# Moving the attentions' preparations and the output store into neighbouring stages, and regrouping the work of a wide attention

## What was changed

The blocks that prepared the three attentions are gone. The narrow ones now start their loads at the head of the attention itself, VectorE clears only the parts of `lanes` and `v_pad` that are not written otherwise, after its first statistics, and ScalarE scales the query weights. The wide attention's weights are loaded during the feed-forward ahead of it (on four semaphores that outlive the stages), GpSimd makes the distances at its start, and VectorE makes the ALiBi rows of two heads ahead of each of the first 8 pairs. The norm of batch 1 moved ahead of the loop, later ones one batch ahead. The store is part of the last stage, one DMA for each batch as it is finished. The loop of the wide attention is written out: products stand two and two together, scores of tile 0 follow the q projection, and v takes one product in every pair. Semaphores are now taken from a pool by number. Not shown: that bookkeeping, two waits in the narrow attention, and removed lines that the kernel above shows.

```diff
-def store(nc, G, out):
...
-def adapters_ffn(nc, G, tag):
+def adapters_ffn(nc, G, tag, load_ahead=None):
...
         with nc.Block() as block:
+            @block.sync
+            def _(sp):
+                if load_ahead:
+                    load_ahead(sp)
...
+                if out is not None:
+                    for b in range(B):
+                        here = slice(b * TB, (b + 1) * TB)
+                        sp.wait_ge(s.z_taken, TB * (b + 1))
+                        sp.dma_start(out.rearrange("b (t p) d -> p (b t) d", p=P)[:, here, :], G.x[:, here, :]).then_inc(s.stored, 16)
+                    sp.wait_ge(s.stored, 16 * B)
...
-        s = semaphores(nc, "nw_loaded lanes_cleared lanes_set")
...
+    s = semaphores(nc, "nw_loaded nw_scaled v_cleared v_set lanes_set")
+    loaded = 16 * len(loads)
+    def load(sp):
+        for to, of in loads:
+            sp.dma_start(to, of).then_inc(s.nw_loaded, 16)
+    def scale_queries(act):
+        act.wait_ge(s.nw_loaded, loaded)
+        for w in (G.nw, G.nb):
+            act.activation(w[:, 0:D], w[:, 0:D], ACT.Copy, scale=scale).then_inc(s.nw_scaled, 1)
+    def clear_values(eng):
+        for i in range(2):
+            eng.memset(G.v_pad[i][:, :, W8 + 1:], 0.0).then_inc(s.v_cleared, 1)
+        for i in range(2):
+            eng.memset(G.v_pad[i][:, :, W8], 1.0).then_inc(s.v_set, 1)
+    def clear_lanes(eng):
+        for lanes in G.lanes:
+            eng.memset(lanes[:, 0, :, SHIFT:], 0.0).then_inc(s.lanes_set, 1)
+            eng.memset(lanes[:, 1, :, SHIFT + 3:], 0.0).then_inc(s.lanes_set, 1)
+            eng.memset(lanes[:, 1, :, SHIFT:SHIFT + 3], 1.0).then_inc(s.lanes_set, 1)
+    return s, loaded, load, scale_queries, clear_values, clear_lanes
+def narrow_attention(nc, G, k, tag, own):
...
                 rest = slice(FIRST, PB)
+                load(sp)
+                sp.wait_ge(made.lanes_set, 3 * len(G.lanes))
                 turn_lanes(0)
...
+                    if j == 0:
+                        pe.wait_ge(made.nw_loaded, loaded)
+                        pe.wait_ge(made.nw_scaled, 1)
                     if j == 1:
...
                     normalise(0, t)
+                clear_lanes(dve)
+                clear_values(dve)
                 dve.wait_ge(s.xn_ready, TB)
                 N.aggregate(dve, do)
...
                         normalise(0, t)
+                scale_queries(act)
                 copy_xnT(0, sa[0][:])
...
-        s = semaphores(nc, "ww_loaded distance_ready alibi_ready")
...
+    s = semaphores(nc, "distance_ready alibi_ready")
+    distance = G.alibi[:, H - 1, :]
+    def load(sp):
+        for n, sem in zip(("Wq", "Wk", "Wv"), (inbound.wq_loaded, inbound.wk_loaded, inbound.wv_loaded)):
+            sp.dma_start(G.ww[n][:], inp["L2_attn_" + n]).then_inc(sem, 16)
+        sp.dma_start(G.wwo[:], inp["L2_attn_Wo"].rearrange("(c p) d -> p c d", p=P)).then_inc(inbound.wo_loaded, 16)
+        sp.dma_start(G.wbo[:], row_layout(inp["L2_attn_bo"])).then_inc(inbound.wo_loaded, 16)
+    def make_distance(pool):
+        pool.iota(distance, pattern=[[-1, L]], base=(TB - 1) * P, channel_multiplier=1,
+                  allow_small_or_imprecise_dtypes=True).then_inc(s.distance_ready, 1)
+        pool.wait_ge(s.distance_ready, 1)
+        pool.affine_select(out=distance, in_=distance, compare_op=ALU.is_ge, fill=-1e30,
+                           base=(TB - 1) * P, pattern=[[-1, L]], channel_multiplier=1).then_inc(s.distance_ready, 1)
+    def make_alibi(dve, h):
+        if h == 0:
+            dve.wait_ge(s.distance_ready, 2)
+        dve.tensor_scalar(G.alibi[:, h, :], distance, float(slopes[h]), None, ALU.mult).then_inc(s.alibi_ready, 1)
+        dve.wait_ge(s.alibi_ready, h + 1)
+    return s, load, make_distance, make_alibi
+def wide_attention(nc, G, tag, own):
...
-                    jp, r = divmod(g - LAG - 2, PB)
+                    before = g - LAG - 2
+                    jp, r = divmod(before, PB)
                     if g:
                         pe.wait_ge(s.k_ready, g)
-                    if g >= LAG + 2:
+                    if before == -1:
+                        pe.wait_ge(s.xnT_ready, 2)
+                    if before >= 0:
+                        pe.wait_ge(s.v_copied, min(before + 1, 2 * TB * (B - 1)))
                         if r == 1 and jp:
                             pe.wait_ge(s.x_added, jp)
-                        if r == 3 and jp + 1 < B:
-                            pe.wait_ge(s.xnT_ready, jp + 2)
-                        if r >= 4 and jp + 1 < B:
-                            pe.wait_ge(s.v_copied, 2 * TB * jp + 2 * (r - 4) + 2)
                     if j and pair == 0:
                         pe.wait_ge(s.xnT_ready, j + 1)
...
                 def v_product(n):
+                    j, r = divmod(n, PB)
+                    pe.wait_ge(s.k_ready, n + LAG + 2)
+                    pe.wait_ge(s.xnT_ready, j + 2)
+                    if r == 1 and j:
+                        pe.wait_ge(s.x_added, j)
+                    if r == 5 and j + 2 < B:
+                        pe.wait_ge(s.xnT_ready, j + 3)
                     t, half = n % (2 * TB) // 2, n % 2
...
                 def norm_T(j):
                     pe.wait_ge(s.xn_ready, TB * (j + 2))
-                    if j >= 0:
-                        pe.wait_ge(s.k_ready, PB * j + 3 + LAG + 2)
+                    if j == 0:
+                        pe.wait_ge(s.k_ready, LAG + 1)
+                    if j > 0:
+                        pe.wait_ge(s.k_ready, PB * (j - 1) + 5 + LAG + 2)
                     for t in range(TB):
                         last = pe.transpose(misc[:, t * P:(t + 1) * P], N.xn[:, t, :], G.ident[:])
                     last.then_inc(s.xnT_psum, 1)
                 norm_T(-1)
                 pe.wait_ge(s.xnT_ready, 1)
+                pe.wait_ge(inbound.wq_loaded, 16)
+                pe.wait_ge(inbound.wk_loaded, 16)
                 for g in range(LAG + 1):
                     project_q(g)
                     project_k(g)
+                    if g == 0:
+                        pe.wait_ge(inbound.wv_loaded, 16)
                     for n in range(2 * TB):
                         if n // len(spare) == g:
                             first_v_product(n)
                     if g < LAG:
                         for t in range(TB):
                             scores(g, t)
+                norm_T(0)
                 pe.wait_ge(s.v_first, 2 * TB)
+                pe.wait_ge(inbound.wo_loaded, 32)
                 for g in range(PAIRS):
                     j, r = divmod(g, PB)
-                    for i in range(TB):
...
+                    ahead, further = g + LAG < PAIRS, g + LAG + 1 < PAIRS
+                    by_keys(g, 0)
+                    if further:
+                        project_q(g + LAG + 1)
+                    if ahead:
+                        scores(g + LAG, 0)
+                    if g:
+                        products(g - 1, TB - 1)
+                    products(g, 0)
+                    if ahead:
+                        scores(g + LAG, 1)
+                    by_keys(g, 1)
+                    if further:
+                        project_k(g + LAG + 1)
+                    by_keys(g, 2)
+                    if r == 1 and j:
+                        out_T(j - 1)
+                    if r == 5 and j + 2 < B:
+                        norm_T(j + 1)
+                    if ahead:
+                        scores(g + LAG, 2)
+                    products(g, 1)
+                    products(g, 2)
+                    if ahead:
+                        scores(g + LAG, 3)
+                    by_keys(g, 3)
+                    if g:
+                        output(g - 1)
+                    if j + 1 < B:
+                        v_product(g)
                 products(PAIRS - 1, TB - 1)
...
                 def bias_and_maximum(g, t):
+                    if g < PB and t == 0:
+                        for a in range(2):
+                            make_alibi(dve, 2 * g + a)
                     if g >= NF and t == 0:
...
                 normalise(0)
+                statistics(1)
+                N.aggregate(dve, do)
                 for g in range(LAG + 1):
                     copy_k(g)
+                    if g == 0:
+                        normalise(1)
                     if g < LAG:
                         for t in range(TB):
                             bias_and_maximum(g, t)
@@ -2738,32 +2797,42 @@
                     normalise_probs(0, t)
                 for g in range(PAIRS):
                     j, r = divmod(g, PB)
-                    for i in range(TB):
...
+                    ahead = g + LAG < PAIRS
+                    if g + 1 < PAIRS:
+                        invert(g + 1)
+                        normalise_probs(g + 1, 0)
+                        normalise_probs(g + 1, 1)
+                    if ahead:
+                        bias_and_maximum(g + LAG, 0)
```

(171 more changed lines are left out.)

5 lines of the change are left out of this document (2 added, 3 removed).

## The program it belongs to

```python
def _L1_attn_ref(x, Wq, bq, Wk, bk, Wv, bv, Wo, bo):          # 16 heads of 8; layer 3's is akin, with two softmaxes
    q = _rope(split_heads(x @ Wq + bq)); k = _rope(split_heads(x @ Wk + bk)); v = split_heads(x @ Wv + bv)
    probs = softmax(einsum('bhqd,bhkd->bhqk', q, k) / sqrt(8))
    return einsum('bhqk,bhkd->bhqd', probs, v) ... @ Wo + bo

def _L2_attn_ref(x, Wq, Wk, Wv, Wo, bo):                       # the wide one: 16 heads of 64, causal, ALiBi
    q, k, v = x @ Wq, x @ Wk, x @ Wv                           # 128 -> 1024 each
    bias = slope[:, None, None] * (pos[:, None] - pos[None, :])
    scores = einsum('bihd,bjhd->bhij', q, k) * 64 ** -0.5 + bias[None]
    attn = softmax(where(causal, scores, -1e30))
    return einsum('bhij,bjhd->bihd', attn, v).reshape(b, n, 1024) @ Wo + bo

x = x + 0.5 * _L2_ffn_ref(layernorm(x), ...)                   # adapters, folded to one matrix
x = x + _L2_attn_ref(layernorm(x), ...)
x = x + 0.5 * _L2_ffn_ref(layernorm(x), ...)
x = x + 0.5 * _L3_ffn_ref(layernorm(x), ...)                   # linear experts, top 2 of 8
x = x + _L3_attn_ref(layernorm(x), ...)
x = x + 0.5 * _L3_ffn_ref(layernorm(x), ...)
```

## The kernel as it stood

| | before |
|---|---|
| device time, median of 3 | 2966.94 us (2966.19 to 2968.7) |
| the profiled execution | 2966.22 us, span 2964.5 us |
| PE busy | 2356.5 us (79%) |
| DVE busy | 2009.4 us (68%) |
| ACT busy | 1861.4 us (63%) |
| POOL busy | 974.5 us (33%) |

### Profiler output for the unedited kernel

How to read it: one execution, slowest core, us unless ns; L and a number is a source line. 1 busy time by engine, 2 the same in 40 slices (tenths; PEclk the granted TensorE clock), 3 DMA queues, 4 the chain that set the end, 5 groups by cost and what they waited for, 6 DMA issues and landing times. The chain is left out here.

```text
span 2964.5 us, 44016 instructions
## 1 busy us (share of the span) xinstructions
PE 2356.5 (79%) x13097; PEld 1220.5 (41%) x13097; DVE 2009.4 (68%) x5780; ACT 1861.4 (63%) x4759; POOL 974.5 (33%) x1296
## 2 busy tenths in 40 slices
PE   4647484738888878499999999997858888888887
PEld 4425453512222246244444444444524444444452
DVE  4616633759899947566666666665568999998854
ACT  2124223327777763377777777776539999999964
POOL 2553275344353332400000000003644444444436
PEclk8778596559999985799999999999769999999979
DMA  6330232023223200000000000000011111111001
GB/s 173 78 53 1 89 69 39 0 42 75 53 49 77 51 8 1 30 1 1 1 1 1 1 1 1 1 1 1 1 34 30 29 30 30 29 30 30 1 1 29
DMA packets 230444, 86.76 MB, mean 29 GB/s; under 512 B 175362, under 2 KB 223298, under 8 KB 230210
## 3 DMA queue, kind: packets, MB, share of 16 engines
q1 hardware_dynamic: 215104, 74.74, 10.8%
q0 software_dynamic: 9856, 7.58, 1.8%
q10 hardware_dynamic: 5250, 1.62, 0.3%
HBM read 26.47 MB, written 15.50 MB: 14 GB/s over the span
## 5 line engine op out<-in xcount | busy, mean ns | idle before, releaser
L2375 ACT ACTIVATE s_pT<-s_ps_t 128x512 f32<-128x512 f32 x1024 | 625.1, 638 | 139.7 <-PE s_ps_t L1975 123.9
L2128 DVE TENSOR_REDUCE s_neg_max<-s_ps_a 128x1 f32<-128x512 f32 x1024 | 666.1, 682 | 63.0 <-PE s_ps_a L1941 53.0
L2366 ACT ACTIVATE s_first<-s_ps_a,s_neg_max 128x512 f32<-128x512 f32 x512 | 390.5, 763 | 25.1 <-DVE s_neg_max L2128 23.4
L2784 ACT ACTIVATE s_e<-s_e,s_neg_max 128x128 f32<-128x128 f32 (+3 forms) x512 | 283.2, 555 | 165.6 <-DVE s_neg_max L2684 163.3
L1987 PE MATMUL s_ps_t<-ident,s_first 128*128 128x128 f32 x2048 | 316.1, 285 | 83.8 <-ACT s_pT L2375 71.3
L2297 POOL TENSOR_SCALAR s_first<-s_first,s_rec 128x512 f32<-128x512 f32 x128 | 232.3, 1815 | 365.6 <-DVE s_rec L2134 359.6
L2684 DVE CUSTOM_DVE_ANT_0 s_e<-s_ps_a,w_alibi 128x128 f32<-128x128 f32 (+3 forms) x512 | 230.7, 487 | 110.9 <-PE s_ps_a L2554 109.9
L1941 PE MATMUL s_ps_a<-s_lanesT 64*128 64x512 bf16 x1024 | 275.2, 401 | 37.3 <-DMA s_lanesT<-n_lanes 20.4
L1987 PEld LDWEIGHTS s_ps_t<-ident,s_first 128*128 128x128 f32 x2048 | 220.8, 141 | 183.5 <-ACT s_pT L2375 141.5
L2002 PE MATMUL s_ps_o<-s_pT,n_v_pad 128*32 128x512 f32 x2048 | 275.9, 612 | 12.2 <-ACT s_oT L2381 12.2
L139 POOL TENSOR_TENSOR s_rstd<-s_ve,minus_half 128x4 f32<-128x4 f32 x24 | 26.4, 1099 | 678.8 <-DVE s_ve L126 678.2
(11 more groups left out here) (382 smaller groups left out, 4079.7 us busy)
## 6 DMA issues: line engine op xcount, KB each, us to landing
s_token_rows<-s_rows SPq DMA_DIRECT2D x4, 1088.0 KB, 5.4
s_x_rows<-x SPq DMA_DIRECT2D x4, 1024.0 KB
x<-s_x_rows SPq DMA_DIRECT2D x8, 512.0 KB, 6.1
s_Wi<-L_ffn_experts_inter SPq DMA_DIRECT2D x2, 1792.0 KB, 8.0
x<-L_attn_x SPq DMA_DIRECT2D x4, 512.0 KB, 7.9
out<-x SPq DMA_DIRECT2D x4, 512.0 KB, 5.3
s_lanesT<-n_lanes SPq DMA_TRANSPOSE x64, 4.1
s_shiftedT<-n_lanes SPq DMA_TRANSPOSE x64, 2.4
```

The source lines that it names most:

```text
L2128: dve.tensor_reduce(neg_max[:, column(n):column(n) + 1], sa[n % NA][:], AX.X, ALU.max, negate=True).then_inc(s.max_ready, 1)
L2366: act.activation(first[:, g % NF, n % PU, :], sa[n % NA][:], ACT.Exp, bias=neg_max[:, n:n + 1], accum_out=sum1[:, n % (NR * PU):n % (NR * ...
L2375: act.activation(pT[:, n % NP, :], st[n % NK][:], ACT.Exp).then_inc(s.probs_ready, 1)
L2784: act.activation(part, part, ACT.Exp, bias=neg_max[:, n:n + 1], scale=-1.0, accum_out=total[:, n:n + 1]).then_inc(s.first_ready, 1)
```

## Measured

Faster: a run takes 1.8% less time than it did.

The changed kernel takes 2912.56 us (median of 4, 2909.89 to 2918.43) against 2966.57 us before; the ratio is 0.9819, 95% interval 0.9802 to 0.9836. That is 54 us less.

A forecast was written before the change was run, and what follows sets the result against it. Serial blocks with TensorE idle, and TensorE itself in the wide attention, were taken to set the time. Blocks 25 us plus wide attention 13 us give 38 us off 2966.9: 2929 us, range 2908 to 2946 us.

The forecast's parts named there:

- Serial blocks: Blocks ahead of the three attentions and the store, with TensorE idle: 25 us less in sum.
- the narrow attentions: Layers 1 and 3: statistics start at once, first product still needs loads and scaling; 7.5 and 5.5 us less.
- The store: End of the kernel: only the last batch's part stays behind the last sum, 6.5 us less.
- Start of the wide attention: Ahead of the wide attention: about 7.5 us go, about 2 us return as batch 1's norm and distances; 5.5 us less.
- Loop of the wide attention: 64 pairs on a busy TensorE: 25 to 30 us less from fewer changes of kind, about half given back, 13 us stay.
- a price of 0.05 to 0.2 us for each change of kind of work: TensorE, wide attention: some 15 changes in a pair of about 12 us; 0.4 to 0.5 us less per pair expected.
- The share given back: Wide attention: bunched work leaves ScalarE less time between turning and multiplying a tile; tight places give back about half.
- ScalarE's copies and VectorE's maxima: Wide attention, other side: TensorE waits over 1 us per pair for these, ending near 2975 us; slower by over 0.2%: 0.04.
- ALiBi in the loop: Wide attention: 5.46 us of ALiBi rows hide, as VectorE is busy only 66.69 of 104 us.

## Afterwards

### Why the prediction was right in sign and range, and short by 16 us

The forecast was 2929 us (2908 to 2946), 38 us off; the kernel took 2912.56 us, 54 us off. The measured cause has two halves of about equal size. The serial blocks that went are worth 27 us: with the old order of work put back in the wide attention and all else changed, the kernel took 2938.71 us instead of 2965.85. And the new order in the wide attention takes 24.6 us out of its loop (768.4 to 743.8 us from the first turn of probabilities to the last group of matmuls), because TensorE changes less often between half-array and full-array work, 8 times instead of 12 in a pair of heads; alone it brought the kernel to 2946.77 us, and with it in the changed kernel the time is 26 us under that of the old order.

**Serial blocks: 25 us forecast, 27 measured.** It was argued that the statistics can start at once but that the narrow attentions still wait for weights whose loads are issued only then: 7.5 and 5.5 us. The barriers give 8.0 and 6.0 us, and the trace shows the wait: ScalarE idles 3.03 and 8.97 us ahead of the scaling until its loads have landed (the second counts the barrier too). The store was put at 6.5 us: 7.9 us between the barriers, and the tail behind the last sum shrank from 10.8 to 3.2 us. The Trainium skill, DMA: Bandwidth & Descriptors (Rules for kernel authors), advises to issue the DMA early, compute, and wait on its semaphore late; this trace agrees: the wide attention's weights, loaded one stage ahead, never made TensorE wait (its first projection waits 0.69 us, for ScalarE's copy of the input), while the scaling in the narrow ones waits for loads issued at their head. The narrow ones could have it too, and didn't get it here.

**Start of the wide attention: 5.5 us forecast, 5.6 measured, partly by luck.** The preparing block took 9.2 us between its barriers (1224.9 to 1234.1), and all of it went. Forecast were 7.5 us less 2 us for the norm of batch 1 and the distances. The norm costs nothing: with the old order put back, and so without it, the first turn came 39.7 us behind the barrier; in another kernel, the changed one with only each pair's output moved ahead of its last scores, it came 39.8 us behind, both at a mean granted clock of 0.83. What came back in the changed kernel are 3.5 us (43.3 us to the first turn, mean clock 0.76), and there the granted clock of TensorE was 0.63 of full speed in 13 us, against 1.00 for the same stretch of the kernel with the moved output:

```profile
1236.00:1249.00 13.00, 9.89 (x34) 4.30 (x34) 6.01 (x26) 7.04 (x20) 0.00 (x0) 1.00 0.00 0
```

So for a part of it the engine ran at the lower of its two levels, 1.2 GHz, right after a sparse start. Four profiled kernels have the norm of batch 1 in their start. Three of them had the drop (43.3 to 44.0 us to the first turn), one had not; why, no run here shows.

**Loop of the wide attention: 13 us forecast, 24.6 measured. This is the step that missed, in its gross term.** The forecast took a price of 0.05 to 0.2 us for each change of kind of work on TensorE and expected 0.4 to 0.5 us less a pair, 25 to 30 us; half of it was struck off for waits of the bunched work. Net, the loop lost 24.6 us. With about 21 us of new waits added back, the fewer changes alone were worth about 46 us, 0.7 us a pair. Two things were put too low. The loop has four changes fewer in a pair (12 before, 8 after), not only the two merged pairs of products, and each cost about 0.18 us, near the upper end. And full-array work that follows products is slower itself, by 0.10 us, which start times of scores and products alone don't show.

The share given back, about half, came out (21 of 46 us), but not where it was expected, so that is luck. ScalarE's copies and VectorE's maxima hardly held TensorE: the waits that the profile names for its matmuls are under 8 us in 725, and ScalarE is busy for 77.5 of 104 us. What held it is one PSUM bank, `misc`, that several kinds of work share. The q projection now stands close behind v and waits in each of 56 pairs for VectorE's copy of v out of it: the turn ahead and the projection take 2.07 us to the scores there and 1.83 in the last batch, which has no v (13 us in the loop). The transposes of the norm and the output wait for the copy of k (8 us). Both are read from the traces; no kernel was run with a bank of their own for them.

By kind, over the loop: the products, merged two and two, take 160.7 us instead of 178.6 to whatever follows. Output, k projection and v, which now follow a turn or each other instead of products, take 156.7 instead of 172.2. The turns (171.9 against 167.3) and the q projection (63.0 against 59.2) give back 8.4 us, and that is the waits: without them both would be shorter than before. -17.9 - 15.5 + 8.4 is -25.0, and the columns computed are the same.

Two reversals of single steps confirm that it is the changes that are paid. With only each pair's output moved from behind the last turn to between products and scores, its time to the next kind rose from 0.86 to 1.06 us in every pair (12.0 us); further waits made the loop 22.9 us longer in all, and the kernel took 2938.57 us. With only the pair's last product split off from the next pair's first, the two groups took 1.38 us instead of 1.22; together with dearer neighbours this is about 0.35 us a pair, but the product also filled the wait for the copy of v, so 0.10 us a pair was left, and the kernel took 2920.55 us. If the gain had come from shorter waits for ScalarE's copies, the moved output and the split products would not take longer to the next kind, as nothing that they wait for came later.

The page TensorEngine Tiling (Array Packing) of the Trainium skill, Key Properties, says that changing the tiling mode drains the TensorE. The kinds here differ in just that: scores use 64 rows, products 64 columns, the others the full array. The traces agree: each step out of scores costs 0.20 us and out of products 0.15 us, and there is no price between full-array kinds such as output and v (0.86 us, columns alone). That it is a drain, and not the weight load behind it, was not tried.

**ALiBi in the loop.** The rows of the ALiBi table, 5.46 us of VectorE's work, were forecast to hide in the loop, where VectorE was busy for 66.69 of 104 us. In the new order it does (94.94 us for the first batch, 94.85 for the next, and the same 94.94 with the table made beforehand). In the old order, with the ALiBi rows made in the loop, the first batch took 98.41 us where it had taken 97.23, and the loop 771.3 us where it had taken 768.4. So it seems that the new order also made room for the moved preparation, which is about 3 of the 8 us by which both halves together (54 us) gave more than each alone (27 and 19). The other 5 are not settled; the stages that no kernel here changed differ by up to 7 us between the profiled executions (599.3 and 604.0 us to the layer 1 attention in the kernels before and after, 597.4 with the old order put back).

### What to carry to other kernels

Where kinds of matmul use different parts of the array, each change costs (here 0.1 to 0.2 us, in the old order about 2 of 12 us for a pair of heads). Read it from the start of one kind to the start of the next behind different neighbours, count the changes of the whole loop, and place half-array groups side by side and full-array work behind full-array work. An engine with room to spare can still hold TensorE up: where two kinds of work share a PSUM bank and come to stand close together, the copy between them is waited for (here 21 us of 46), and the list of waits may not name it. A small preparing block between barriers costs its whole length (9.2 us for 5.46 us of VectorE's work), and what a stage needs first is best loaded one stage ahead.

### What the runs showed of the hardware that was not expected

- A full-array projection that follows 64-column products is slower itself: 0.96 us to the next kind instead of 0.86, on top of the 0.15 us that the products pay. A turn that follows scores takes 0.06 us more than its columns, on top of the 0.20 us of the scores. So a change can be paid for on both sides of it.
- The start-up of the wide attention took 43.3 us with a second stretch of about 10 us at the lower clock and 39.8 us without, for the same order of instructions up to the loop (mean granted clock 0.76 and 0.83).
- A wait of about 0.17 us ahead of a matmul, met in 56 pairs, stands in no list of waits, as the modelled end of the matmuls ahead covers it. It shows in the start of the q projection, 0.10 to 0.15 us behind VectorE's copy each time, and the projection that starts so late takes 0.07 us more to the next kind.
